# The attention sum's scatter products as two f32r products of the rows' high and low halves

### What is the reference?

```python
ex = jnp.exp(alpha - amax[dst])
denom = jax.ops.segment_sum(ex, dst, num_segments=n)
attn = ex / jnp.maximum(denom[dst], 1e-10)
out = jax.ops.segment_sum(h_src * attn[..., None], dst, num_segments=n)
return out.reshape(n, H * D) + bias
...
x = _layernorm(x + _L2_gnn_ref(...), axis=-1)
x = _layernorm(x + _L3_gnn_ref(...), axis=-1)   # begins with einsum('ni,rio->nro', h, weight), 20 relations of 256x256
```

### Which lines change?

A step's product of f32 rows becomes two f32r products with the same marks, which are now written as f32r: one by the rows' high half (the row rounded to f32r), one by the low half (row minus high half), both into the same PSUM bank. Halves are made for two steps at a time (128x528). ScalarE makes all 415 high halves, copying from the ring to one of four places. The low half overwrites the rows in the ring; GpSimd makes it for the first pair of steps of each chunk, behind the weighing of the next chunk, and VectorE for the second pair. The places of the high halves are taken from ends of A and work and from `srcf` and `types`, so the index computation that read them moves into the softmax stage, and the load into `srcf` moves to the end of the sum stage's list of transfers. TensorE waits at each pair for both halves, instead of at each chunk for weighing and exp.

```diff
@@ -91,8 +91,9 @@
         W, W_r = sb_both("W", [P, 2 * NSC])
         dloc = sb("dloc", [P, KP + G])
         norm = sb("norm", [P, KP + G])
-        srcf = sb("srcf", [P, KP])
-        types = sb("types", [P, 3, KP], U8)
+        srcf, srcf_r = sb_both("srcf", [P, KP])
+        type_words, type_words_r = sb_both("types", [P, 3 * KP // 4])
+        types = type_words[:, :].bitcast(U8).rearrange("p (n k) -> p n k", n=3)
         idx = sb("idx", [P, KP + RU], I32)
         win = sb("win", [1, KP], U8)
         walk_win = sb("walk_win", [1, KP], U8)
@@ -100,7 +101,7 @@
         ring, ring_r = sb_both("ring", [P, U, GROW])
         onehot = sb("onehot", [P, G, P])
         stat = onehot[:, 7, 0:48].rearrange("p (n c) -> p n c", c=8)
-        targets1 = sb("targets1", [P, G * P])
+        targets1, targets1_r = sb_both("targets1", [P, G * P])
         enc = A[:, NSC + 64:NSC + 64 + 4 * HROW].rearrange("p (n e c) -> p n e c", n=2, e=2)
         prod = A[:, NSC + 1280:NSC + 1280 + 4 * HROW].rearrange("p (n e c) -> p n e c", n=2, e=2)
         work, work_r = sb_both("work", [P, 2048])
@@ -167,12 +168,19 @@
         S_BANKS = R3 * D // 512
         s_acc = XF[:, 0:NW1 * GROW].rearrange("p (w c) -> p w c", c=GROW)
         s_rows = [ring[:, c * CH:(c + 1) * CH, :] for c in range(U // CH)]
-        s_marks = targets1[:, :].rearrange("p (s e) -> p s e", e=P)
+        s_marks = targets1_r[:, :].rearrange("p (s e) -> p s e", e=P)
+        HALVES = -(-STEPS // 2)
+        HW_ = 2 * GROW
+        s_row_high = [t.rearrange("p (s c) -> p s c", c=GROW) for t in (
+            A_r[:, 2 * NSC + 16 - HW_:2 * NSC + 16], work_r[:, 1152:1152 + HW_], srcf_r[:, 0:HW_], type_words_r[:, 0:HW_])]
+        s_row_low = [ring_r[:, m * 2:m * 2 + 2, :] for m in range(U // 2)]
+        s_xt_high_of, s_xt_low_of = (work_r[:, at:at + 512].rearrange("p (u c n) -> p u c n", u=2, c=2) for at in (128, 640))
         s_ex = work[:, 0:4 * CH * HEADS].rearrange("p (c k h) -> p c k h", c=4, h=HEADS)
         s_high = W_r[:, 0:WS].rearrange("p (c n) -> p c n", c=2)
         s_low = A_r[:, 0:WS].rearrange("p (c n) -> p c n", c=2)
         s_unit = [A[:, WS:WS + WS // 4], W[:, WS:WS + WS // 4]]
         s_raw = [u[:, 0:1024].rearrange("p (c n) -> p c n", c=2) for u in s_unit]
+        assert WS + WS // 4 <= 2 * NSC + 16 - HW_ and HW_ <= 3 * KP // 4 and 4 * CH * HEADS <= 128
         assert KP % CH == 0 and BLK == CH and WS + WS // 4 <= 2 * NSC and S_BANKS % 2 == 0
         NR = U
         SB = 3
@@ -349,6 +357,7 @@
         s_row = [sem(f"s_row{c}") for c in range(U // CH)]
         s_ex_in = [sem(f"s_ex_in{c}") for c in range(4)]
         s_exp, s_weighed, s_marked, s_done, s_added, s_ln = (sem("s_" + n) for n in ("exp", "weighed", "marked", "done", "added", "ln"))
+        s_split_high, s_split_low, s_split_odd = (sem("s_split_" + n) for n in ("high", "low", "odd"))
         s_w_high, s_w_low, s_xt_high, s_xt_ready, s_bank_full, s_bank_free = (
             sem("s_" + n) for n in ("w_high", "w_low", "xt_high", "xt_ready", "bank_full", "bank_free"))
         s_raw_in, s_unit_free = ([sem(f"s_{n}{u}") for u in range(2)] for n in ("raw_in", "unit_free"))
@@ -593,8 +602,6 @@
 
                 for c in range(4):
                     load_rows(c)
-                sp.wait_ge(v_idx, 2)
-                sp.dma_start(srcf[:, 0:STEPS], walk_dst[:, 0:STEPS]).then_inc(v_walk, 16)
                 for b in range(S_BANKS):
                     if b >= 2:
                         sp.wait_ge(s_w_low, b - 1)
@@ -624,6 +631,9 @@
                         if j == 2 and q >= 1:
                             store_unit(q - 1, 1)
                 store_unit(NW1 - 1, 1)
+                sp.wait_ge(s_done, STEPS)
+                sp.wait_ge(v_idx, 2)
+                sp.dma_start(srcf[:, 0:STEPS], walk_dst[:, 0:STEPS]).then_inc(v_walk, 16)
                 for u in range(2):
                     sp.wait_ge(s_unit_free[u], 16 * NW1)
                     sp.wait_ge(f_x_out[u], 16 * ((3 * NW1 + 1 - u) // 2))
@@ -714,11 +724,23 @@
                 pool.memset(XF[:, 0:NW1 * GROW], 0.0)
 
             def weigh(_):
-                for c in range(CHUNKS):
+                def weighed(c):
                     rows_ = s_rows[c % 4][:, :, HEADS:GROW].rearrange("p k (h d) -> p k h d", d=HD)
                     pool.wait_ge(s_row[c % 4], 16 * (c // 4 + 1))
                     pool.wait_ge(s_ex_in[c % 4], 16 * (c // 4 + 1))
                     pool.tensor_tensor(rows_, rows_, s_ex[:, c % 4].unsqueeze(3).to_broadcast([P, CH, HEADS, HD]), ALU.mult).then_inc(s_weighed, 1)
+
+                def low(m):
+                    pool.wait_ge(s_split_high, m + 1)
+                    pool.tensor_tensor(s_row_low[m % 8], ring[:, m % 8 * 2:m % 8 * 2 + 2, :], s_row_high[m % 4].bitcast(F32),
+                                       ALU.subtract).then_inc(s_split_low, 1)
+
+                weighed(0)
+                for c in range(CHUNKS):
+                    if c + 1 < CHUNKS:
+                        weighed(c + 1)
+                    if 2 * c < HALVES:
+                        low(2 * c)
 
             run(pool, {"layer0": layer0_records, "fused": fused_gathers, "gat": fused_gathers, "last": fused_gathers, "scores": scores, "softmax": clear, "sum": weigh})
 
@@ -1225,6 +1247,8 @@
                         ins = dve.tensor_copy(key, dv[:, :, i * BLK + b:i * BLK + b + 1].to_broadcast([P, QS, HEADS]))
                     ins.then_inc(m_copied, 1)
 
+                dve.scalar_tensor_tensor(idx[:, 0:TILES], srcf[:, 0:TILES], float(walk3.rels), types[:, walk3.tcol, 0:TILES],
+                                         ALU.mult, ALU.add).then_inc(v_idx, 1)
                 dve.wait_ge(m_evac, 2 * QB)
 
                 ch(dve.tensor_tensor(penalty[:, 1:NSC], keyT[:, 1:NSC], keyT[:, 0:NSC - 1], ALU.not_equal))
@@ -1341,15 +1365,21 @@
                     if p >= 2:
                         dve.wait_ge(s_bank_full, S_BANKS * (p - 1))
                     dve.wait_ge(f_turned, 2 * NW1 + p + 1)
-                    dve.tensor_copy(xt_high[:, p % 2, :, :], turned(p)).then_inc(s_xt_high, 1)
+                    dve.tensor_copy(s_xt_high_of[:, p % 2, :, :], turned(p)).then_inc(s_xt_high, 1)
 
                 def xt_low_part(p):
                     dve.wait_ge(s_xt_high, p + 1)
-                    dve.tensor_tensor(xt_low[:, p % 2, :, :], turned(p), xt_high[:, p % 2, :, :].bitcast(F32), ALU.subtract).then_inc(s_xt_ready, 1)
+                    dve.tensor_tensor(s_xt_low_of[:, p % 2, :, :], turned(p), s_xt_high_of[:, p % 2, :, :].bitcast(F32), ALU.subtract).then_inc(s_xt_ready, 1)
+
+                def row_low(m):
+                    dve.wait_ge(s_split_high, m + 1)
+                    dve.tensor_tensor(s_row_low[m % 8], ring[:, m % 8 * 2:m % 8 * 2 + 2, :], s_row_high[m % 4].bitcast(F32),
+                                      ALU.subtract).then_inc(s_split_odd, 1)
 
                 window_of = [None]
                 for c in range(2):
                     mark(c)
+                row_low(1)
                 window = register_of(win, 0, NW1 - 1)
                 for k in range(NW1 + 1):
                     p = k - 1
@@ -1367,9 +1397,8 @@
                             window = window_next
                             if s % CH == CH - 1 and c + 2 < CHUNKS:
                                 mark(c + 2)
-                        if k == 0 and j == 2:
-                            dve.scalar_tensor_tensor(idx[:, 0:TILES], srcf[:, 0:TILES], float(walk3.rels), types[:, walk3.tcol, 0:TILES],
-                                                     ALU.mult, ALU.add).then_inc(v_idx, 1)
+                            if s % CH == 2 and s // 2 + 2 < HALVES:
+                                row_low(s // 2 + 2)
                         if k == 0 and 4 <= j < 4 + S_BANKS:
                             low(j - 4)
                         if k >= 1:
@@ -1519,6 +1548,13 @@
                     act.wait_ge(s_ex_in[c % 4], 16 * (c // 4 + 1))
                     act.activation(s_rows[c % 4][:, :, 0:HEADS], s_ex[:, c % 4], ACT.Copy).then_inc(s_exp, 1)
 
+                def row_high(m):
+                    act.wait_ge(s_exp, m // 2 + 1)
+                    act.wait_ge(s_weighed, m // 2 + 1)
+                    if m >= 4:
+                        act.wait_ge(s_done, 2 * (m - 4) + 2)
+                    act.activation(s_row_high[m % 4], ring[:, m % 8 * 2:m % 8 * 2 + 2, :], ACT.Copy).then_inc(s_split_high, 1)
+
                 def high(b):
                     bank = slice(b * 512, (b + 1) * 512)
                     act.wait_ge(s_raw_in[b % 2], 32 * (b // 2 + 1))
@@ -1533,12 +1569,16 @@
 
                 for c in range(2):
                     exps(c)
+                for m in range(3):
+                    row_high(m)
                 for k in range(NW1 + 2):
                     p, q = k - 1, k - 2
                     for j in range(SLOT):
                         s = k * SLOT + j
```

(14 more changed lines are left out.)

### What did one profiled run look like?

The page is one execution under the profiler, slowest core; times in us unless marked ns, Lnnn a source line. Parts: engine busy times, 40 slices in busy tenths (PEclk is TensorE's granted clock), DMA queues, the critical chain, the costliest instruction groups (busy, mean ns, idle before and its releaser), DMA issues.

```text
span 6126.1 us, 84741 instructions
## 1 busy us (share of the span) xinstructions
PE 4895.4 (80%) x22799; PEld 3544.5 (58%) x22800; DVE 3899.3 (64%) x9627; ACT 1543.2 (25%) x3075; POOL 3487.1 (57%) x3412
## 2 busy tenths in 40 slices
PE   8999789999977777776666666279999997767775
PEld 7888658888864333343444444158777775433333
DVE  6666676655557666666666666866666665656555
ACT  4555315555530000002222222123333331000000
POOL 0000277777757777777777777133333334777776
PEclk9999889999988887888878888689999998776667
DMA  5888646666644444447777777166767774344443
GB/s 227 336 338 348 271 139 236 235 226 232 231 165 116 127 128 128 127 128 218 243 243 243 243 242 243 48 210 238 240 232 239 238 238 146 112 119 117 118 119 112
DMA packets 403045, 1216.55 MB, mean 199 GB/s; under 512 B 128834, under 2 KB 205100, under 8 KB 351717
## 3 DMA queue, kind: packets, MB, share of 16 engines
q1 hardware_dynamic: 248101, 783.55, 35.5%
q0 software_dynamic: 154560, 428.42, 24.4%
HBM read 623.34 MB, written 588.32 MB: 198 GB/s over the span
## 4 chain that ended last, share of the span: by engine, by line
PE 62%; DVE 12%; issue 10%; POOL 6%; DMA 5%; DVEq 3%; SPq 2%; ACT 1%; POOLq 0%; ACTq 0%
PE ps L1681 23%; PE ps L1863 11%; PE ps L1705 9%; PE ps L1846 6%; PE ps L1639 5%; PE ps L1621 5%; POOL ring L708 3%; DVEq L986 3%; POOL A L708 3%; DMA work<-place_dram 2%; DVE A L1021 2%; DVE W L1021 2%; SPq L542 1%; PE ps L1758 1%; DMA A<-gat_table,ix 1%
## 5 line engine op out<-in xcount | busy, mean ns | idle before, releaser
L696 POOL DMA_INDIRECT ring<-table,idx x2202 | 2107.8, 957 | 689.2 <-issue 394.9
L1681 PE MATMUL ps<-ring,W 128*128 128x256 f32 x2936 | 1040.1, 472 | 273.7 <-DVE W L1021 130.1
L1681 PEld LDWEIGHTS ps<-ring,W 128*128 128x128 f32 x2936 | 608.4, 228 | 616.0 <-DVE W L1021 271.5
L721 POOL TENSOR_TENSOR ring<-ring,work 128x1024 f32<-128x1024 f32 x208 | 408.3, 1964 | 811.5 <-DMA ring<-rows_dram 811.4
L1681 PE MATMUL ps<-ring,A 128*128 128x256 f32 x1468 | 568.3, 489 | 247.0 <-DVE A L1021 199.1
L1863 PE MATMUL ps<-W_r,work_r 128*128 128x512 f32 x1960 | 704.6, 442 | 0.0
L1034 DVE TENSOR_TENSOR X<-X,ps 128x256 f32 x1660 | 685.6, 413 | 12.1 <-PE ps L1681 9.9
L1366 DVE TENSOR_TENSOR X<-X,ps 128x264 f32 x830 | 352.4, 425 | 353.5 <-PE ps L1846 297.7
L1681 PEld LDWEIGHTS ps<-ring,A 128*128 128x128 f32 x1468 | 281.3, 228 | 499.2 <-DVE A L1021 342.4
L1705 PE MATMUL ps<-W_r,work_r 128*128 128x512 f32 x1568 | 562.5, 441 | 0.0
L1021 DVE TENSOR_SCALAR W<-iota,srcf,norm 128x128 f32<-128x128 f32 x830 | 301.4, 364 | 364.2 <-PE ps L1681 361.1
(11 more groups left out here) (299 smaller groups left out, 8101.1 us busy)
## 6 DMA issues: line engine op xcount, KB each, us to landing
ring<-rows_dram SPq DMA_DIRECT2D x208, 528.0 KB, 4.6
table<-A SPq DMA_DIRECT2D x50, 2048.0 KB, 9.6
table<-A SPq DMA_DIRECT2D x98, 1024.0 KB, 4.5
table<-X SPq DMA_DIRECT2D x48, 2048.0 KB, 10.7
table<-A SPq DMA_DIRECT2D x49, 1280.0 KB, 5.5
table<-W SPq DMA_DIRECT2D x49, 1280.0 KB, 7.0
rows_dram<-ring SPq DMA_DIRECT2D x52, 1056.0 KB, 4.7
rows_dram<-A SPq DMA_DIRECT2D x52, 1056.0 KB, 4.7
```

The source lines that it names most:

```text
L696: pool.indirect_dma_start(out=f_ring[:, m % NR, :], out_offset=None, in_=src, in_offset=bass.IndirectOffsetOnAxis(ap=idx[:, EDGES + m:EDGE ...
L721: pool.tensor_tensor(rows_, rows_, s_ex[:, c % 4].unsqueeze(3).to_broadcast([P, CH, HEADS, HD]), ALU.mult).then_inc(s_weighed, 1)
L1681: pe.matmul(ps[:, n % banks, 0:D], marks_[:, n % G, :], rows, start=True, stop=True).then_inc(wk.step_done, 1)
```

### How fast was the old version?

| | before |
|---|---|
| time, median of 3 (lowest to highest) | 6124.87 us (6124.85 to 6128.02) |
| profiled execution, its own time | 6127.93 us |
| its span in the profile | 6126.1 us |
| first step of the sum stage begins | 3985.9 us |
| last step product begins | 5086.6 us at the latest |
| steps 4200 to 4600 us: PE busy | 396.03 of 400 us, granted clock 1.00 |
| the same stretch: DVE busy | 260.69 us |
| the same stretch: POOL busy | 149.67 us |
| the same stretch: ACT busy | 123.12 us |
| the same stretch: DMA share | 0.70 |

### What was predicted before the run?

TensorE bounds the sum stage before; after, VectorE's 4.95 us per four steps plus 0.2 us of mutual waiting make 5.15 against 5.25 us, over 207 groups a gain of about 20 us: 6105 us, range 6035 to 6175.

### Faster or slower?

The edit cost 1.4% of the run time.

The changed kernel takes 6214.20 us (median of 7 runs, 6208.35 to 6220.30) against 6126.03 us before (8 runs): a ratio of 1.0145, 95% interval 1.0134 to 1.0157. It is about 88 us slower. Its profiled execution has a span of 6216.0 us.

A forecast was written before the change was run, and what follows sets the result against it.

The forecast's parts named there:

- TensorE's saving: Sum stage: a step's products fall from 0.45 to 0.24 us, worth about 170 us before VectorE takes most back.
- The ideal of 4.3 us: Sum stage: TensorE's forecast time per four steps with the cheaper f32r products, down from about 5.1 us.
- VectorE as the engine that takes the gain back: Sum stage: VectorE, given one 128x528 subtraction per four steps, would need 4.95 us, leaving a gain of about 20 us.
- gaps that no matmul causes: Sum stage: idle time of VectorE not spent waiting for products, put at 0.3 us per four steps.
- mutual waiting: Sum stage: 0.2 us per four steps added for three PSUM banks between two nearly full engines, TensorE and VectorE.
- The GpSimd subtraction: Sum stage: GpSimd's low half was to raise its work from 1.92 to about 2.9 us per four steps.
- What stands behind GpSimd: Sum stage: VectorE's subtraction costs about 1.05 us, marks and row work about 0.2 us more per four steps.
- The risk named on the other side: Sum stage: late low halves or a lower clock give 5.5 us per four steps, about 6175 us; slower given 0.35.

### Why was the prediction wrong?

The prediction forecast a gain of 20 us, 6105 us in a range of 6035 to 6175; the kernel became 88 us slower, 6214.20 us. The main cause: making the low halves (a row minus its rounded high half) moved the stage's limit from TensorE to VectorE, and the subtractions that GpSimd makes cost time on VectorE too. VectorE's busy time rose from 3.42 to 4.89 us per four steps; with 0.40 us of gaps that no product causes and 0.36 us of waits for products that is nearly all of the 5.69 us that four steps now take, against 5.24 us before. With GpSimd's subtractions alone left out the kernel took 6100.15 us, with VectorE's alone 6093.33 us, with both 6030.18 us, although TensorE kept two f32r products per step in all three. With GpSimd's subtractions made but not waited for it took 6205.27 us. So making them costs 105 us, and VectorE, with the same instructions, was busy 4.82 us per four steps with them and 4.29 us without: its instructions stand behind GpSimd's.

Point by point:

- **TensorE's saving: right.** A step was put at 0.24 us instead of 0.45 us; the products follow each other by 0.12 us. Without any low half the stage ran at 4.78 us per four steps against 5.24 before, and the kernel took 97 us less (6030.18 against 6127.11 us for the kernel before in the same set of runs). The ideal of 4.3 us was not reached: TensorE was busy 4.48 us and waited for the rest.
- **VectorE as the engine that takes the gain back: right in kind, too small in size.** This is the step that failed. The sum was 4.95 us for VectorE (4.65 us busy and 0.3 us of gaps that no matmul causes) and 0.2 us of mutual waiting, 5.15 us. Measured were 4.89 us busy, 0.40 us of such gaps ((19.6 + 16.5 + 12.9) us x 4 / 492), and 0.36 us of waits for products (44.7 x 4 / 492): with small remainders 5.69 us. Each term was too low, and the sum had only 0.1 us to spare against 5.25. Of the 0.54 us missed, 0.24 us is busy time and the rest gaps and waits.
- **The GpSimd subtraction was sized from the wrong instruction.** It was scaled by width from the weighing, 1.92 us for 1024 columns, to about 1.0 us for 528. The weighing reads one of its inputs as a broadcast; the subtraction reads two full ones. It took 1.30 us at the shortest and 1.59 us on average. GpSimd was busy 3.55 us per four steps, where 2.9 us was forecast. Per column the shortest subtraction cost 2.46 ns and the shortest weighing (1.91 us) 1.87 ns; that the broadcast is the reason is not shown by a run. The Trainium skill's page GPSIMD Engine Reference, section 3.1 Elementwise — side-by-side cycle accounting, puts a two-input `tensor_tensor` at about 2.6 cycles per element. An estimate from that page, 528 x 2.6 / 1.2 GHz, is 1.14 us without any dispatch; the shortest one in the trace took 0.15 us more. For the weighing the same estimate, 1024 x 2.6 / 1.2 GHz, is 2.22 us, above the 1.91 us measured.
- **What stands behind GpSimd: only part of it was counted.** The subtraction on VectorE was put at 1.05 us and took 1.18. The marks (the 0/1 matrices of four steps) were to lengthen and did not (1042 ns before, 1037 after). The window's own work did: its four SBUF instructions (division by the summed exp, residual, normalisation and the clamp of the sum) went from 0.63 us per four steps (84.0 us over 534 steps) to 1.09 us (134.3 us over 492). That is 0.46 us, where 0.2 us stood for marks and window work together. These durations overlap at their ends (after the change, the durations of VectorE's groups add up to 665 us, its busy time is 602 us), so they add up to more than the 0.24 us that the busy time was short of.
- **The risk named on the other side: mostly the wrong mechanism.** It was that late low halves, or a lower clock, hold TensorE up, at 6175 us. Not waiting for GpSimd's low halves gave back 9 us. The granted clock was 0.96 in the 700 us instead of 1.00. Of their 35 slices of 20 us, the 20 at full clock began 14.5 additions on average, 5.52 us per four steps, and the other 15 began 13.5. If the clock alone made that difference it would be 0.17 of the 0.45 us lost. It need not be: with GpSimd's subtractions made but not waited for, the 20 slices at full clock began 14.2 additions and the others 14.4. How much the clock cost stays open.

A check on the cause is in the timelines. In 4100 to 4800 us of the changed kernel, the 82 of VectorE's subtractions that began during a GpSimd instruction took 1.42 us on average, and all ended 0.56 to 0.57 us behind it; the 29 that met none took 0.70 us. For the marks it was 1.51 us (53) and 0.68 us (52). The Trainium skill's page SBUF — State Buffer, section Who interferes with whom, states that a VectorE instruction with two SBUF inputs contends with a GpSimd instruction that reads SBUF, and that one with a single SBUF input outside the 2-port modes does not. By that rule the additions with one input in PSUM go free: they took 425 ns before and 420 ns after, and the trace agrees. The window's statistics (128x256, one SBUF input) went free too: the 20 that began under GpSimd took 414 ns, like those before the change. The two tensor-scalar instructions of the window read one SBUF input of data as well, but were lengthened: the normalisation took 1.61 us when it began under GpSimd (16) and 0.40 us when it met no GpSimd instruction (12).

The two shares are not independent: leaving out GpSimd's subtractions gave 114 us and VectorE's 121 us, but both together 184 us. Left open: how much of the 121 us that VectorE's subtractions cost is their own 0.70 us and how much their wait behind GpSimd. From the durations it is 0.70 of 1.18 us, but no run separated the two.

### What carries over to other kernels?

A cheaper product is worth only the room that the next engine has left, and the helper work that makes it cheap is to be added to that engine first: here TensorE gained 0.21 us per step while VectorE was given 1.5 us per four steps. Work moved to GpSimd is not free for VectorE: here the VectorE instructions with two SBUF inputs that began under a GpSimd instruction lasted until behind it, and so did the tensor-scalar ones, while additions with an input in PSUM and statistics did not. So look in the trace for the instructions that lengthen, add their waits behind GpSimd to VectorE's load, and size a GpSimd instruction from one with the same inputs, not the same engine alone.

### What did the runs show of the hardware?

- The wait goes both ways. GpSimd's subtraction took 1.30 us at the shortest and had a median of 1.76 us in the changed kernel; without VectorE's subtractions the median was 1.52 us. From 4100 to 4800 us of the changed kernel, the 57 that began while a VectorE subtraction ran took 1.75 us on average, and the 16 that began under an addition with an input in PSUM took 1.32 us.

```profile
L735 POOL TENSOR_TENSOR ring_r<-ring,A_r x104: 1297/1757/1813, 3985.9 to 5164.7; 128x528 fp32r<-128x528 f32 x104
```

(changed kernel, instructions of one line: duration ns minimum/median/maximum), and the run without VectorE's low halves:

```profile
L735 POOL TENSOR_TENSOR ring_r<-ring,A_r x104: 1297/1518/1813, 3984.9 to 5048.5; 128x528 fp32r<-128x528 f32 x104
```

- A tensor-scalar instruction of 128x8 elements, the clamp of the summed exp, was lengthened as well: the median was 171 ns before and 704 ns after. The longest took 1.88 us in both kernels; before the change few of them met a GpSimd instruction (8 of 31 began under one from 4100 to 4800 us, 21 of 29 after).
